# Memory outputs of a routed-attention kernel brought back to tokens by an indirect DMA through DRAM instead of by a placement matmul

**Profiler page.** How to read it: one execution, slowest core, us unless ns; L and a number is a source line. 1 busy time by engine, 2 the same in 40 slices (tenths; PEclk the granted TensorE clock), 3 DMA queues, 4 the chain that set the end, 5 groups by cost and what they waited for, 6 DMA issues and landing times.

```text
span 308.4 us, 13140 instructions
## 1 busy us (share of the span) xinstructions
PE 262.8 (85%) x5098; PEld 205.1 (66%) x5098; DVE 241.8 (78%) x962; ACT 183.9 (60%) x506; POOL 50.0 (16%) x47
## 2 busy tenths in 40 slices
PE   0666787898799899989897989988998999879795
PEld 0425466676676778668775877677867886767674
DVE  4452993888799789997999799979996898724774
ACT  2217169477765966769475955596666776335442
POOL 8221051015102310231002300231022100000000
PEclk9999598699999999999999999999999999999999
DMA  7600000000000000000000000000000000000000
GB/s 252 190 1 3 0 0 4 5 0 4 5 3 0 4 5 20 0 0 0 7 10 0 0 0 17 0 0 0 17 1 5 4 19 2 3 5 19 0 17 18
DMA packets 4757, 4.97 MB, mean 16 GB/s; under 512 B 224, under 2 KB 4448, under 8 KB 4592
## 3 DMA queue, kind: packets, MB, share of 16 engines
q1 hardware_dynamic: 4720, 4.46, 4.6%
HBM read 3.41 MB, written 1.05 MB: 14 GB/s over the span
## 4 chain that ended last, share of the span: by engine, by line
DVE 36%; PE 28%; issue 16%; ACT 13%; DMA 3%; DVEq 2%; SPq 1%; POOL 0%; ACTq 0%
PE bank L1368 5%; PE bank L1397 4%; DVE ke L563 4%; DVE acc L514 4%; DVE qx L555 4%; PE bank L1184 3%; DVE pq L574 3%; DMA wts<-late_dram 3%; DVE sg L523 3%; PE bank L1259 2%; PE bank L1333 2%; PE bank L1156 2%; DVE cp L532 2%; PE bank L1229 2%; DVE keep L496 1%
## 5 line engine op out<-in xcount | busy, mean ns | idle before, releaser
L962 ACT ACTIVATE hid<-bank,wts 128x256 f32<-128x256 f32 x64 | 30.5, 477 | 30.2 <-PE bank L1368 30.1
L514 DVE SCALAR_TENSOR_TENSOR acc<-bank,ew,acc 128x128 f32<-128x128 f32 x112 | 33.9, 345 | 9.6 <-PE bank L1397 7.5
L1397 PEld LDWEIGHTS bank<-wts,hid 128*128 128x128 f32 x256 | 36.8, 190 | 6.5 <-ACT hid L962 3.0
L1397 PE MATMUL bank<-wts,hid 128*128 128x128 f32 x256 | 40.1, 279 | 0.4
L1368 PE MATMUL bank<-xmT,wts 128*128 128x256 f32 x112 | 35.9, 404 | 4.0 <-DVE acc L514 3.3
L798 POOL TENSOR_TENSOR keepw<-keep,rwf 128x1024 f32<-128x1024 f32 x8 | 16.4, 2044 | 121.0 <-PE bank L1166 116.5
L1259 PE MATMUL bank<-qx,kc 64*32 64x128 f32 x576 | 29.9, 288 | 4.1 <-issue 3.7
L954 ACT ACTIVATE scores<-bank 128x512 f32<-128x512 f32 x48 | 26.1, 605 | 6.7 <-PE bank L1259 6.7
L574 DVE TENSOR_TENSOR pq<-ke,qT 128x48 f32<-128x48 f32 (+3 forms) x64 | 23.6, 379 | 0.0
L1368 PEld LDWEIGHTS bank<-xmT,wts 128*128 128x128 f32 x112 | 16.9, 190 | 9.0 <-DVE acc L514 5.3
L1245 PE MATMUL bank<-qx,km 64*16 64x32 f32 (+2 forms) x1152 | 21.7, 196 | 0.9 <-DVE qx L555 0.6
(11 more groups left out here) (176 smaller groups left out, 606.5 us busy)
## 6 DMA issues: line engine op xcount, KB each, us to landing
wts<-late_dram SPq DMA_DIRECT2D x1, 1677.5 KB, 8.4
x_sb<-x_dram SPq DMA_DIRECT2D x1, 896.0 KB, 10.8
out_dram<-acc SPq DMA_DIRECT2D x7, 128.0 KB, 1.8
cst<-early_dram SPq DMA_DIRECT2D x1, 440.0 KB, 3.6
x_sb<-x_dram SPq DMA_DIRECT2D x1, 128.0 KB, 2.2
b<-b_dram SPq DMA_DIRECT2D x1, 128.0 KB, 4.4
out_dram<-acc_last SPq DMA_DIRECT2D x1, 128.0 KB, 1.8
dw<-decay_dram SPq DMA_DIRECT2D x1, 60.0 KB, 3.1
```

The costliest lines, as they stand in the source:

```text
L514: s = v.scalar_tensor_tensor(out=total[:, t, :], in0=y_bank(b, e)[:, t * D:(t + 1) * D], scalar=expert_weights(b)[:, t, e:e + 1], in1=tota ...
L962: a.activation(hid[:, e % 2, :], hid_bank(b, e)[:, 0:S], ACT.Relu, bias=b1[:, e:e + 1]).then_inc(hid_in.sem, 1)
L1397: s = mm(y_bank(b, e)[:, t * D:(t + 1) * D], hid[:, e % 2, t * P:(t + 1) * P], W2[:, e, :], start=True, stop=True)
```

**Timings so far.**

- median of 3 runs: 312.12 us (309.97 to 312.6)
- the profiled execution, its own time: 310.24 us
- its span: 308.4 us
- busy: PE, DVE, ACT, POOL: 262.8 (85%), 241.8 (78%), 183.9 (60%), 50.0 us (16%)
- chain that ended last: DVE 36%, PE 28%, issue 16%, ACT 13%, DMA 3%

**Computes.**

```python
probs = jax.nn.softmax(x @ w_gate, -1)
rw, sel = jax.lax.top_k(probs, 2)                 # 2 of 4 memories for each token
rw = rw / rw.sum(-1, keepdims=True)
tx, trunc, sorted_idx, mask = _transform(x, routing_mask, sel)   # the last 128 tokens of each memory
o_mem = jnp.moveaxis(_gla(to_t(q), to_t(k), to_t(v), to_t(gk)), 0, 2)
o_rout = _reconstruct(o_mem, trunc, sorted_idx, rw, mask, b, s0) # per token: sum over its 2 memories, weighted
o = o_rout + o_sh                                 # o_sh: attention shared by all tokens
o = o * jax.lax.rsqrt(jnp.mean(o * o, -1, keepdims=True) + EPS) * norm_w
o = o * (g * jax.nn.sigmoid(g))
return o.reshape(b, s0, DV) @ w_o
...
x = x + attn(_layernorm(x));  x = x + ffn(_layernorm(x))         # ffn: top 2 of 8 experts
```

**Patch.** For the first 7 sequences the 8 transposes, the copy to `keepT`, the `keepw` product on GpSimd and the 8 placement matmuls are gone. SyncE stores `om` (512 rows of 128 floats) to a DRAM tensor; GpSimd waits for it and issues four indirect DMAs, one for each token tile and choice, that fetch 128 rows each into `found`; VectorE adds them to the shared part by four `scalar_tensor_tensor`, weighted by `share` (the routing weight, or 0 where the token was dropped). Five small VectorE steps in `place` work out rows and shares. The last sequence keeps the matmuls. The order in the turn changes as well: VectorE has the reciprocal (`gate_sigmoid`) at the head of the turn and the output norm of b - 1 later; ScalarE has `projected(b + 1, 0)` and `score_rows(b, 0)` ahead of `head_guess` and no copy to `osb`; TensorE has `pair_scores(b, 0)` ahead of `first_hidden`, `cross_state` and `pair_scores(b, 2)` earlier, `turn_out`, `project_out` and `rank` later.

```diff
+FOUND = 16 * T * TOPK
...
+            sp.sem_inc(rows_out, 16)
 
             def store(b):
                 sp.wait_ge(*acc_done.after(b, EXPERTS[-1]))
                 sp.dma_start(out[bass.ts(b, S), :].rearrange("(n p) d -> p n d", p=P),
                              expert_sum(b)[:, :, :]).then_inc(stored, 16)
 
-            with sp.Fori(0, B - 1) as b:
+            def store_memories(b):
+
+                sp.wait_ge(*mem_in.after(b, "om"))
+                if not is_first(b):
+                    sp.wait_ge(rows_found, b * FOUND)
+                sp.dma_start(om_rows.rearrange("(m s) n -> s m n", m=M), om[:, :, :]).then_inc(rows_out, 16)
+
+            store_memories(0)
+            store_memories(1)
+            with sp.Fori(0, B - 3) as b:
                 store(b)
-            store(B - 1)
+                store_memories(b + 2)
+            for b in range(B - 3, B):
+                store(b)
...
                 v.tensor_tensor(keep[:].rearrange("p t m s -> p (t m) s"), iota.unsqueeze(1).to_broadcast([P, T * M, P]),
                                 key[:].rearrange("p t m -> p (t m)").unsqueeze(2).to_broadcast([P, T * M, P]),
                                 ALU.is_equal).then_inc(route.sem, 1)
+                yield
+
+
+                now = bass.ds(b * T * TOPK, T * TOPK)
+                v.tensor_tensor(slots[:], hot[:], key[:].unsqueeze(2).to_broadcast([P, T, TOPK, M]),
+                                ALU.mult).then_inc(route.sem, 1)
+                yield
+                dve.wait_ge(*route.after(b, "slots"))
+                v.tensor_reduce(slot[:, 0], slots[:], AX_X, ALU.add).then_inc(route.sem, 1)
+                yield
+                dve.wait_ge(*route.after(b, "slot"))
+                v.scalar_tensor_tensor(out=share_all[:, now].rearrange("p (t k) -> p t k", t=T), in0=slot[:, 0], scalar=0.0,
+                                       in1=rw[:], op0=ALU.is_ge, op1=ALU.mult).then_inc(route.sem, 1)
+                yield
+                v.tensor_scalar(slot[:, 1], slot[:, 0], 0.0, None, ALU.max).then_inc(route.sem, 1)
+                yield
+                dve.wait_ge(*route.after(b, "floor"))
+                v.scalar_tensor_tensor(out=row_all[:, now].rearrange("p (t k) -> p t k", t=T), in0=topf[:], scalar=float(P),
+                                       in1=slot[:, 1], op0=ALU.mult, op1=ALU.add).then_inc(route.sem, 1)
...
+            def whole_output(b):
+
+                if is_last(b):
+                    dve.wait_ge(*o_mm.after(b, "o"))
+                    v.tensor_copy(osb[:].rearrange("p t n -> p (t n)"), OUT[:, 0:S]).then_inc(head.sem, 1)
+                    return
+                v.tensor_copy(share[:], share_all[:, bass.ds(b * T * TOPK, T * TOPK)]).then_inc(parts.sem, 1)
+                dve.wait_ge(*parts.after(b, "share"))
+                dve.wait_ge(*o_mm.after(b, "o"))
+                dve.wait_ge(rows_found, (b + 1) * FOUND)
+                for t in range(T):
+                    s = v.scalar_tensor_tensor(out=osb[:, t, :], in0=found[:, t * TOPK, :],
+                                               scalar=share[:, t * TOPK:t * TOPK + 1], in1=OUT[:, t * DV:(t + 1) * DV],
+                                               op0=ALU.mult, op1=ALU.add)
+                s.then_inc(parts.sem, 1)
+                dve.wait_ge(*parts.after(b, "first"))
+                for t in range(T):
+                    s = v.scalar_tensor_tensor(out=osb[:, t, :], in0=found[:, t * TOPK + 1, :],
+                                               scalar=share[:, t * TOPK + 1:t * TOPK + 2], in1=osb[:, t, :], op0=ALU.mult,
+                                               op1=ALU.add)
+                s.then_inc(head.sem, 1)
...
-                in_turn(before and head_sums(b - 1), ahead and token_stats(b + 2))
+                gate_sigmoid(b)
+                if before:
+                    whole_output(b - 1)
+                in_turn(ahead and token_stats(b + 2), chain_starts(b))
+                in_turn(before and head_sums(b - 1))
+                in_turn(ahead and token_norm(b + 2))
+                expert(0)
                 in_turn(before and head_norm(b - 1))
-                in_turn(ahead and token_norm(b + 2), chain_starts(b))
-                expert(0)
-                in_turn(before and first_residual(b - 1))
                 expert(1)
                 expert(2)
+                in_turn(before and first_residual(b - 1))
+                expert(3)
                 in_turn(before and second_norm(b - 1), ahead and gate_shift(b + 2))
                 in_turn(ahead and choose(b + 2), following and block_decays(b + 1))
-                expert(3)
                 expert(4)
                 if following:
                     block_queries(b + 1)
...
-                    gate_sigmoid(b + 1)
...
-                pool.wait_ge(*turn_mm.before(b, "t1"))
...
+            def find_rows(b):
+
+                if not is_first(b):
+                    pool.wait_ge(rows_found, b * FOUND)
+                g.tensor_copy(row[:], row_all[:, bass.ds(b * T * TOPK, T * TOPK)]).then_inc(recall.sem, 1)
+                pool.wait_ge(*recall.after(b, "row"))
+                pool.wait_ge(rows_out, (b + 2) * 16)
+                pool.sem_inc(passed[2], 1)
+                for j in range(T * TOPK):
+                    g.indirect_dma_start(found[:, j, :], None, om_rows, bass.IndirectOffsetOnAxis(ap=row[:, j:j + 1], axis=0),
+                                         bounds_check=M * P - 1).then_inc(rows_found, 16)
...
-                route_weights(0)
...
             def iteration(b, late, before, following, ahead):
-                if following:
+                if before:
+                    find_rows(b - 1)
+                if following and is_last(b + 1):
                     route_weights(b + 1)
...
-            def outputs(b):
-                act.wait_ge(*o_mm.after(b, "o"))
-                act.wait_ge(*head.before(b, "scaled"))
-                a.activation(osb[:].rearrange("p t n -> p (t n)"), OUT[:, 0:S], ACT.Copy).then_inc(o_in.sem, 1)
-                act.wait_ge(*o_in.after(b, "copy"))
+            def squares(b):
+                act.wait_ge(*head.after(b, "whole"))
                 a.activation(osq[:], osb[:], ACT.Square).then_inc(o_in.sem, 1)
...
+                act.wait_ge(rows_out, (b + 1) * 16)
                 a.activation(om[:].rearrange("p m n -> p (m n)"), MEM[:], ACT.Copy).then_inc(mem_in.sem, 1)
...
-                if before:
-                    outputs(b - 1)
                 values(b, range(0, 1))
                 values(b, range(1, 2))
-                turned_places(b)
                 if following:
                     gathered(b + 1)
+                    projected(b + 1, 0)
                     shared_tokens(b + 1)
                 values(b, range(2, NP))
-                if before:
-                    head_guess(b - 1)
                 if following:
                     gate_exps(b + 1)
+                if is_last(b):
+                    turned_places(b)
+                score_rows(b, 0)
+                expert(0)
+                if before:
+                    squares(b - 1)
                 if ahead:
                     rstd_guess(b + 2, 0)
-                if following:
-                    projected(b + 1, 0)
-                expert(0)
-                score_rows(b, 0)
                 expert(1)
                 if following:
                     projected(b + 1, 1)
                 if before:
-                    turned_out(b - 1)
+                    head_guess(b - 1)
                 expert(2)
                 if following:
                     projected(b + 1, 2)
+                expert(3)
+                if before:
+                    turned_out(b - 1)
                 if ahead:
                     turned_tokens(b + 2)
                 if following:
...
                     rstd_guess(b - 1, 1)
                 if ahead:
                     token_rows(b + 2)
-                expert(3)
+                expert(4)
                 if following:
                     decays(b + 1)
                 if ahead:
                     gate_softmax(b + 2)
-                expert(4)
                 score_rows(b, 1)
-                half_keys(b)
                 expert(5)
                 expert(6)
+                half_keys(b)
+                score_rows(b, 2)
                 expert(7)
                 if before:
                     turned_norm(b - 1)
-                score_rows(b, 2)
                 attended(b)
                 memory_rows(b)
                 if before:
                     turned_weights(b - 1)
                 if following:
-                    reaching_queries(b + 1)
                     own_blocks(b + 1)
                     near_scores(b + 1)
+                    reaching_queries(b + 1)
...
-                    mm(OUT[:, t * DV:(t + 1) * DV], shT[:, t * P:(t + 1) * P], ident, start=(t == 0), stop=False,
-                       skip_group_check=True, is_transpose=True)
```

(83 more changed lines are left out.)

**Effect.** The kernel now needs 2.1% more time.

The changed kernel took 318.8 us (median of 4 runs, 316.07 to 318.9), beside 311.38 us of the kernel before (4 runs); the ratio is 1.021, 95% interval 1.016 to 1.026. It is slower by 2.1%.

A forecast was written before the change was run, and what follows sets the result against it. It took VectorE, in order, to set the steady turn: 33.2 - 1.6 (product gone) + 2.1 (added work) - 1.0 (idle recovered) = 32.7 us. Six turns give -3 us, the first turns another 3 us: 306 us, between 298 and 317.

The forecast's parts named there:

- The `keepw` product on GpSimd ran into VectorE: Steady turn: the 1.90 us product slows VectorE's small L606 to 1.91 us; without it VectorE gets back about 1.6 us.
- VectorE sets the steady turn: Steady turn of 33.2 us: VectorE, busy 30.06 us and in order, sets its length; 32.7 us after the change.
- The start was to gain 3 us: First turns: the same `keepw` product stands in the way there, so removing it gives another 3 us.
- The rows come in time: Fetched rows land at 164, with 7 us for four fetches; VectorE wants them near 166, a small margin.
- the steady turn's gain of 0.5 us: Each of six turns: 33.2 - 1.6 + 2.1 - 1.0 = 32.7 us, together -3 us.
- The rival: Head of six turns: fetches over 2 us each or holding up VectorE, some 2 us waiting, 319 us; slower: chance 0.20.

**Why the prediction was wrong.**

The prediction said 306 us (298 to 317) and faster; the kernel before has 311.4 us and the changed one 318.8.

- **The `keepw` product on GpSimd ran into VectorE: right.** A product of 64x96 on VectorE that stood beside it took 1849 ns in the median and takes 262 ns now. The Trainium skill, "GPSIMD Engine Reference", section "Key points", has GpSimd share its SBUF interfaces with VectorE, with contention for VectorE's instructions in a two-port mode or with two SBUF inputs; the two durations agree with the sharing, and no run here shows which of the two cases this product is.
- **VectorE sets the steady turn, 33.2 us before and 32.7 after: not tested, and the gain was larger.** The steady turn fell to 31.4 to 31.7 us. TensorE lost its placement work and ScalarE its copies in the same edit, and no run tells their share from VectorE's. The start was to gain 3 us and gained 2.1 (four query products beside the first `keepw` took 4.14 us, and 1.41 without it).
- **The rows come in time: right for the steady turns only.** The way from the start of `om`'s copy to the rows was put at 9.5 us and took 11.7 in turn 1 (that of the second sequence): 4.5 us until the first fetch starts, 5.3 for four issues of 1.0 to 1.2 us with 0.3 between them, 1.9 to VectorE's use. In the steady turns VectorE needs them after about 11 us, and waits for 0.2 us or less. In turns 1, 2 and 7 it is there earlier and waits for 2.7, 2.1 and 2.8 us. Without store, fetches and waits the kernel took 313.5 us, so the round trip costs 5.3 us by the times and 4.4 by the ratios to the kernel before; with store and fetches running but nobody waiting it took 314.6, so the cost is waiting.
- **The step that failed: the sum took the steady turn's gain of 0.5 us six times and gave the edge turns (the first and last ones) nothing but gains.** Counted from one copy of the memories' outputs to the next, three of seven turns ran as steady ones. Turn 1, that of the second sequence, which holds no expert work, went from 25.8 to 36.7 us, and turns 6 and 7 lost 3.2 us together, against 6.6 us won at the start and in turns 3 to 5.
- **The rival named the right size for a wrong reason.** It said 319 us, from fetches of over 2 us each and 2 us of waiting in each of six turns. The fetches took 1.0 to 1.7 us, and VectorE's waits for the rows sum to 7.9 us, nearly all outside the steady turns. That its number is that of the measurement is luck.

The main cause of the 7.4 us is turn 1, which grew by 10.8 us because VectorE has the first output ready late and TensorE, with the rest of its work behind the transposes of that output, stands idle for 6.0 us. Two edits take it back, each by about half. The first is the round trip, the store to DRAM and the fetches back: 4.4 to 5.3 us of the time. The second is the work that stands behind the wait: with one score block (136 small products that make attention scores) moved ahead of the transposes, in that turn alone and with the fetches in place, the kernel took 313.4 us, 5.4 less, and the turn 29.4 us instead of 36.7. With both edits, the memories' share of the output left out, it took 308.9 us, 1% below the kernel before. The kernel before had two score blocks behind these transposes as well, but came to them without a wait; what the change did is to make the output late and to take away work of TensorE ahead of it (the 8 transposes, 1.0 us). Even without the round trip TensorE waits for 3.4 us, as the output also hangs on VectorE's new order and on the sums it took over; no run separates these two.

Behind the wait come two score blocks, a stop of 2.64 us in the second, and the attention at the clock's lower level (1.2 GHz; 2.79 us against 1.52). That stretch takes 19.3 us where it took 12.5. In the steady turns twenty products of the experts (174.0 to 179.7 us in turn 4) and more stand between the first score block and the transposes, and TensorE doesn't wait there. Nor does it stop: these turns are later rounds of a loop, in which no packet of instructions of 16 KB moves.

What is open: how the second part divides into idle time, stop and clock. Filling the wait with idle products held the clock up but left the turn at 36.6 us and the time at 320.9; that run also moved all code behind it by 48 instructions and gained stops of its own, so it doesn't size the clock's share. That the stops are missing instructions rests on the traces: each of 29 ends 2.3 to 3.0 us after a 16 KB packet of the instruction queue starts; no run changed that alone. The 3.2 us of turns 6 and 7 are explained in part: 1.1 and 1.5 us go with the round trip.

**What to carry to other kernels.**

A pipelined loop has to be costed turn by turn: work that hides a long trip in the steady turns is missing in the first and last ones, and with 8 sequences these are over half of the turns. When an order is rearranged around a late result, look in each turn outside the loop for what an in-order engine can still do ahead of the wait; moving one block of work there was worth 5.4 us. Small edits there shift where TensorE stops (48 more instructions came with a stop of 1.85 us in a later turn), so a profile is worth a look before a difference of 1 or 2 us is put down to the edit. A trip through DRAM and back by indirect fetches of 128 rows each has to be planned with about 11 us from producer to consumer.

**What the runs showed of the hardware.**

- An indirect fetch of 128 rows costs GpSimd 1.0 to 1.7 us of issue (1133 ns in the mean of 28), with 0.3 us between two; the rows of the last one were in use 1.9 us after its issue ended. The store of 256 KB lands in 2.3 us. These fetches, beside a VectorE that was busy for 29.3 of 31.7 us, delayed it little: with them running unwaited the steady turns were the same as without them.
- TensorE can stop in the middle of a row of small products that wait for nothing: 29 stops of 0.8 to 2.7 us in eight traces, the kernel before included (1.86 us in turn 7), each ending 2.3 to 3.0 us after a 16 KB packet of the instruction queue starts. In turn 1 it came within two score blocks in a row (272 instructions in 2.8 us, then 218 in 1.4, at 7 to 10 ns each). The later rounds of the loop on the chip move no such packet and have no such stop.
- Around such stops and idle time the granted clock was 0.50: for 6.8 and 10.2 us in turn 1 of the changed kernel, in which the attention of 48 products took 2.79 instead of 1.52 us, and for 30.7 us with both score blocks moved.
